# The shared expert as a stage of its own between mixer and experts, with the token sort spread over two of its batches

### What does this kernel compute?

```python
def gated_rmsnorm(y, z, w):
    x = y * silu(z)                                    # 1,024 columns
    return x * rsqrt(mean(x * x) + EPS) * w

def ffn(x):                                            # x: 4096 x 512
    scores = softmax(x @ gate_w.T)
    topk_w, topk_i = top_k(scores, 2)
    h = silu(einsum('nh,ehi->eni', x, w_gate)) * einsum('nh,ehi->eni', x, w_up)
    eo = einsum('eni,eih->enh', h, w_down)             # 8 experts
    y = sum_over_chosen(topk_w, eo)
    return y + (silu(x @ sw_gate) * (x @ sw_up)) @ sw_down   # shared expert

xn = layernorm(x)
s = gated_rmsnorm(ssd(conv(xn @ W_in)), z, norm_w) @ W_out
return x + s * silu(ffn(xn))
```

### What was edited?

The old sorting stage becomes a shared-expert stage. The mixer also stores its transposed normed tokens (high and low parts) in HBM, and in its last batch loads the shared expert's weights; at its end ScalarE makes their high and GpSimd their low parts. The new stage runs gate, up and down of the shared expert for all batches, stores the rows `shared_rows`, and sums the squares of y with matmuls of 2 columns where there were 128. The steps of the sort lie between the gate/up and down groups of batches 0 and 1. Expert 0's weights are split in batch 6. The expert stage also loads and splits W_out, at expert 1, and the first tile of y. The last stage has per tile 24 matmuls, the gather of two expert rows, and the combination with rows of x and `shared_rows`; psY is double. SBUF addresses are now laid out by hand.

```diff
 # mixer, SyncE: per batch, and in the last batch
+                    for i in range(2):
+                        sp.dma_start(xnT_dram[b, i], xnT[i][:, :, :].rearrange("p k l -> p (k l)").bitcast(F32)
+                                     ).then_inc(xnT_stored, 16)
+                    if last:
+                        wait_full(sp, b, f"p{PAIRS - 1}")
+                        load_shared(sp)
 # mixer, the end of ScalarE's and of GpSimd's program
+                act.wait_ge(ws_loaded, 16 * 5)
+                for part, cols in WS_PIECES:
+                    s.activation(ws[0][part, cols], ws_raw[part, cols], ACT.Copy).then_inc(ws_hi, 1)
...
+                for n, (part, cols) in enumerate(WS_PIECES):
+                    pool.wait_ge(ws_hi, n + 1)
+                    if n:
+                        pool.wait_ge(ws_lo, n)
+                    g.tensor_tensor(ws[1][part, cols], ws_raw[part, cols], ws[0][part, cols].bitcast(F32),
+                                    ALU.subtract).then_inc(ws_lo, 1)
+                pool.wait_ge(ws_lo, len(WS_PIECES))
 # shared-expert stage, TensorE
+                def gate_up(b, two, i, j):
+
+                    if j == 0 and not is_now(b, 0):
+                        pe.wait_ge(xT_loaded[i], (two + i) * 32)
+                    pe.wait_ge(hid_done, b * NJ + j + 1)
+                    for g in range(2 if j < SF else 1):
+                        m = 0
+                        for k in range(KH):
+                            for a, c in PARTS:
+                                ins = t_.matmul(psG[:, j % 2, g, :], ws[a][:, sw_cols(k, j, g)],
+                                                xT[i][c][:, k, :], start=(m == 0), stop=(m == 3 * KH - 1))
+                                m += 1
+                    ins.then_inc(gu_full, 1)
...
+                def squares(b, t):
...
+                    pe.wait_ge(yred_done, b * C + t + 1)
+                    t_.matmul(psQ[:, t, :], yred[:, t % 2, :], ones[:, 0:2], start=True, stop=True
+                              ).then_inc(sq_full, 1)
...
+                def batch(b, two, i):
+                    for j in range(1, NJ):
+                        gate_up(b, two, i, j)
+                        if is_now(b, 0) and j == 1:
+                            count()
+                        if j >= 2:
+                            squares(b, j - 2)
+                        if is_now(b, 1) and j <= 2:
+                            place(5 + j)
+                    if is_now(b, 0):
+                        place(0)
+                    if not is_now(b, B - 1):
+                        if i == 0:
+                            gate_up(b + 1, two, 1, 0)
+                        else:
+                            gate_up(b + 1, two + 1, 0, 0)
+                    if is_now(b, 0):
+                        place(1)
+                    for t in range(C):
+                        down(b, t)
+                        if is_now(b, 0):
+                            place(2 + t)
 # shared-expert stage, VectorE
+                def batch(b, two, i):
+                    for j in range(1, NJ):
+                        product(b, j)
+                        hidden(b, j - 1)
+                        if j == 1 and not is_now(b, 0):
+                            read_squares(b - 1)
+                        if j <= C:
+                            reduce_squares(b, j - 1)
+                        if is_now(b, 0):
+                            if j == 1:
+                                rank()
+                            elif j == 2:
+                                locate()
+                            elif j == 3:
+                                tiles()
+                                heat(0)
+                            elif j == 4:
+                                heat(1)
...
 # expert stage, ScalarE's split (VectorE makes wo[1] and the low part of y likewise)
+                    if isinstance(expert, int) and expert == 1:
+                        act.wait_ge(nw_loaded, 16)
+                        act.wait_ge(wo_loaded, 16)
+                        for k in range(XT):
+                            s.activation(wo[0][:, k, :], wo_raw[:, k, :], ACT.Copy, scale=nw_col[:, k:k + 1]
+                                         ).then_inc(wo_hi, 1)
+                        act.wait_ge(y_loaded[0], 16)
+                        s.activation(yT[0][0][:, :], y_raw[:, 0, :], ACT.Copy).then_inc(yT_hi, 1)
 # last stage, SyncE, per tile
+                        if not last:
+                            sp.wait_ge(yT_lo, i + 1)
+                            sp.dma_start(y_raw[:, t, :], y_dram[b + 1, t]).then_inc(y_loaded[t], 16)
+                        sp.wait_ge(res_done, i + 1)
+                        sp.dma_start(out_rows[i], xrow[t][:, :]).then_inc(res_stored[t], 16)
+                        if not last:
+                            sp.dma_start(moe[t][:, :], sh_rows[i + C]).then_inc(sh_loaded[t], 16)
+                            if t:
+                                next_x(t - 1)
 # last stage, GpSimd and VectorE, per tile
+                        if not last:
+                            pool.wait_ge(moe_done, b * C + t + 1)
+                            fetch(b + 1, t)
...
+                    for t in range(C):
+                        if not (last and t == C - 1):
+                            split_y(*after_tile(b, t))
+                            experts_part(*after_tile(b, t))
+                        combine(b, t)
```

More of the change, by code:

```diff
@@ L82, in program, with __init__, __call__, part @@
     xn_tok = xn_dram.rearrange("(b c p) h -> b p c h", b=B, p=P)
+    x_rows, out_rows = (d.rearrange("b (c p) h -> (b c) p h", p=P) for d in (x, out))
+    xnT_dram = nc.dram_tensor("xn_turned", (B, 2, P, H // P * L), F32).ap()
+    sh_dram = nc.dram_tensor("shared_rows", (N, H), F32).ap()
+    sh_rows = sh_dram.rearrange("(t p) h -> t p h", p=P)
+    SBUF_FROM, SBUF_TO = 16512, 229344
+    class Region:
+        def __init__(self, at, end):
+            self.at, self.end = at, end
+        def __call__(self, name, shape, dt=F32):
+            size = 4
+            for n in shape[1:]:
+                size *= n
+            at, self.at = self.at, self.at + -(-size // 32) * 32
+            if self.at > self.end:
+                raise ValueError(f"{name} does not fit: {self.at} of {self.end}")
+            return nc.alloc_sbuf_tensor_at(name, shape, dt, offset=at)
+        def part(self, size):
+            at, self.at = self.at, self.at + size
+            return Region(at, self.at)
     outer = ExitStack()
     with outer:
-        def keep(name, shape, dt=F32):
-            return outer.enter_context(nc.sbuf_tensor(name, shape, dt))
+        sbuf = Region(SBUF_FROM, SBUF_TO)
+        keep = sbuf.part(4544)
         ident = keep("ident", [P, P])
@@ L97, in program, with outer_sem @@
         const_made = outer.enter_context(nc.semaphore("const_made"))
-        y_stored = [outer.enter_context(nc.semaphore(f"y{i}_stored")) for i in range(2)]
+        weight = [keep(f"weight_{k}", [P, NT]) for k in range(TOP)]
+        row_of = [keep(f"row_of_{k}", [P, NT], U32) for k in range(TOP)]
+        token_of = keep("token_of", [P, NQ], U32)
+        first_pair = keep("first_pair", [P, E + 1], I32)
+        y_scale = keep("y_scale", [P, NT])
+        nw_col = keep("nw_col", [P, XT])
+        xnT_at = sbuf.part(2 * 4 * KH * L)
+        w_at = sbuf.part(2 * 4 * KH * (INNER + CONV))
+        free_at = sbuf.at
+        xnT = [xnT_at(f"xnT_{p}", [P, KH, L], F32R) for p in ("hi", "lo")]
+        SF = IS // P
+        NJ = SF + 1
+        HALF = P // 2
+        SK = 2 * IS
+        SGU = KH * SK
+        WSH = SGU + NJ * H
+        assert IS == SF * P + HALF
+        ws_at = Region(w_at.at, w_at.end)
+        ws = [ws_at(f"ws_{p}", [P, WSH], F32R) for p in ("hi", "lo")]
+        ws_raw = Region(ws_at.at - 4 * WSH, w_at.end)("ws_raw", [P, WSH])
+        def outer_sem(name):
+            return outer.enter_context(nc.semaphore(name))
+        y_stored = [outer_sem(f"y{i}_stored") for i in range(2)]
+        ws_loaded = outer_sem("ws_loaded")
+        ws_hi = outer_sem("ws_hi")
+        ws_lo = outer_sem("ws_lo")
+        every = slice(0, P)
+        WS_PIECES = (*((every, slice(k * SK, (k + 1) * SK)) for k in range(KH)),
+                     (every, slice(SGU, SGU + SF * H)), (slice(HALF, P), slice(SGU + SF * H, WSH)))
         stage = ExitStack()
         with stage:
-            def sb(name, shape, dt=F32):
-                return stage.enter_context(nc.sbuf_tensor(name, shape, dt))
+            sb = Region(free_at, SBUF_TO)
             def sem(name):
                 return stage.enter_context(nc.semaphore(name))
-            w_part = [sb(f"w_in_{p}", [P, KH, INNER + CONV], F32R) for p in ("hi", "lo")]
+            w_part = [w_at(f"w_in_{p}", [P, KH, INNER + CONV], F32R) for p in ("hi", "lo")]
             DL = 32
@@ L340, in _, with batch @@
                                  ).then_inc(rows_zeroed, 16)
```

(215 more changed lines are left out.)

694 lines of the change are left out of this document (278 added, 416 removed).

### Where does the old version spend its time?

How to read it: one execution, slowest core, us unless ns; L and a number is a source line. 1 busy time by engine, 2 the same in 40 slices (tenths; PEclk the granted TensorE clock), 3 DMA queues, 4 the chain that set the end, 5 groups by cost and what they waited for, 6 DMA issues and landing times. The chain is left out here.

```text
span 1972.4 us, 30802 instructions
## 1 busy us (share of the span) xinstructions
PE 1850.1 (94%) x10342; PEld 1517.5 (77%) x10343; DVE 1095.4 (56%) x1887; ACT 833.6 (42%) x1534; POOL 573.9 (29%) x586
## 2 busy tenths in 40 slices
PE   4999999999999995399999999998999999999998
PEld 3777777777878773398989898887777777777776
DVE  5777777768677779733323333342644544544544
ACT  3656474655646564144443443442222222222222
POOL 1344351615242435433223323332601001001000
PEclk9999999999999997599999999999999999999999
DMA  6020101011120204333133323334333233233232
GB/s 215 22 86 11 74 11 74 21 64 41 44 76 9 85 0 151 110 108 129 64 123 113 113 80 124 113 108 149 107 107 119 72 106 118 73 106 118 73 106 96
DMA packets 87059, 173.63 MB, mean 88 GB/s; under 512 B 17153, under 2 KB 31489, under 8 KB 86785
## 3 DMA queue, kind: packets, MB, share of 16 engines
q1 hardware_dynamic: 67056, 136.08, 19.4%
q0 software_dynamic: 11360, 37.23, 6.0%
q10 hardware_dynamic: 8624, 0.10, 0.2%
HBM read 116.75 MB, written 56.62 MB: 88 GB/s over the span
## 5 line engine op out<-in xcount | busy, mean ns | idle before, releaser
L1197 PE MATMUL psG<-xsT_hi,we_hi 128*128 128x256 f32 (+1 forms) x888 | 249.7, 281 | 1.5 <-DVE xsT_lo L1299 1.5
L1197 PE MATMUL psG<-xsT_hi,we_lo 128*128 128x256 f32 (+1 forms) x888 | 249.1, 281 | 0.0
L1197 PE MATMUL psG<-xsT_lo,we_hi 128*128 128x256 f32 (+1 forms) x888 | 249.0, 280 | 0.0
L363 PE MATMUL psD<-xnT_hi,w_in_hi 128*128 128x512 f32 x576 | 229.6, 399 | 0.0
L363 PE MATMUL psD<-xnT_hi,w_in_lo 128*128 128x512 f32 x576 | 228.0, 396 | 0.0
L363 PE MATMUL psD<-xnT_lo,w_in_hi 128*128 128x512 f32 x576 | 227.9, 396 | 0.0
L1306 DVE TENSOR_TENSOR hid<-psG,gate 128x256 f32<-128x256 f32 (+1 forms) x111 | 46.2, 422 | 295.0 <-ACT gate L1254 294.9
L295 POOL TENSOR_TENSOR seg_rhs_hi<-upto,dA_hi 128x1024 fp32r<-128x1024 f32 x64 | 135.8, 2143 | 243.1 <-DVE dA_lo L710 243.1
L666 DVE SCALAR_TENSOR_TENSOR acc<-psD,cw,acc 128x511 f32<-128x511 f32 (+2 forms) x240 | 168.5, 744 | 32.5 <-ACT acc L531 28.9
L1197 PEld LDWEIGHTS psG<-xsT_hi,we_hi 128*128 128x128 f32 (+1 forms) x888 | 159.8, 180 | 3.5 <-issue 1.9
L1197 PEld LDWEIGHTS psG<-xsT_lo,we_hi 128*128 128x128 f32 (+1 forms) x888 | 160.2, 180 | 1.6
(11 more groups left out here) (240 smaller groups left out, 4173.2 us busy)
## 6 DMA issues: line engine op xcount, KB each, us to landing
expert_rows<-eo SPq DMA_DIRECT2D x74, 256.0 KB, 2.6
y_raw<-mixer_y SPq DMA_DIRECT2D x36, 512.0 KB, 3.5
mixer_y<-ybuf SPq DMA_DIRECT2D x32, 512.0 KB, 2.6
xrow<-_attn_hidden_states_dram SPq DMA_DIRECT2D x9, 1024.0 KB, 5.4
c_xnrow<-xn_rows SPq DMA_DIRECT2D x9, 1024.0 KB, 6.3
room<-_attn_hidden_states_dram SPq DMA_DIRECT2D x34, 256.0 KB, 2.6
xn_rows<-xrow SPq DMA_DIRECT2D x8, 1024.0 KB, 4.7
out_dram<-room SPq DMA_DIRECT2D x32, 256.0 KB, 2.0
```

The source lines that it names most:

```text
L363: ins = t.matmul(dst, w[s][:, k, j * P:(j + 1) * P], xnT[m][:, k, :], start=(n == 0), stop=(n == 3 * KH - 1))
L1197: ins = t.matmul(psG[0:rows, j, g, 0:PAIR], we[slot][a][:, c0:c0 + rows], xsT[c][:, k, :], start=(m == 0), stop=(m == 3 * KH - 1))
```

### What were the times without the change?

| what | before |
|---|---|
| time, median of 3 runs | 1973.74 us (1973.01 to 1974.67) |
| profiled execution's own time | 1974.38 us |
| its span in the trace | 1972.4 us |
| TensorE (PE) busy | 1850.1 us, 94% |
| VectorE (DVE) busy | 1095.4 us, 56% |
| ScalarE (ACT) busy | 833.6 us, 42% |
| GpSimd (POOL) busy | 573.9 us, 29% |
| mean granted TensorE clock | 0.976 |
| moved by DMA | 173.63 MB, 88 GB/s over the span |
| TensorE's longest waits: for the one-hot tiles of the sort | 36.4 us |

### Faster or slower?

Faster: a run takes 1.7% less time than it did.

The changed kernel takes 1939.63 us (median of 4 runs, 1939.46 to 1940.84) against 1974.2 us before (4 runs, 1973.01 to 1975.47): ratio 0.9826, 95% interval 0.9809 to 0.9843. It is 34.6 us faster, where 48 had been forecast (1926 us, range 1905 to 1950).

A forecast was written before the change was run, and what follows sets the result against it. TensorE was taken to bound the kernel nearly everywhere except between mixer and experts. Savings of 77 us (53 from the gap) less 29 of costs, all estimates, gave net 48: 1926 us, range 1905 to 1950.

The forecast's parts named there:

- the gap: Between mixer and next stage: 74.5 us shrinks to about 21, saving 53, with about 19 for GpSimd's shared-weight subtractions.
- The step that failed: Shared stage's start: sort's matmuls 9 us, waits for the sort in batch 0 about 2, low clock 1.5.
- the sort's matmuls: Moved into the new shared-expert stage: still cost 9 us of TensorE time.
- waits "in batch 0": Shared stage, batch 0: TensorE waits about 2 us for the sort.
- the low clock after the gap: Start of the shared stage: TensorE's low clock costs 1.5 us.
- The risk in the last stage: Last stage: 1.84 MB a tile takes 5.2 us of 5.6, almost full; 5 to 20 us allowed as lost.
- The rival, transfers at 200 GB/s: Last stage: 9.2 us a tile, 115 us more over 32 tiles, about 2040 us; chance of slower 0.05.
- The experts began: Between shared stage and experts: a further stage start costs 6 to 7 us.
- The last batch drained: End of the shared stage: draining the last batch costs 3 us.
- The last stage's start: From last expert matmul to last stage: no transposes of its own, 9.3 us becomes perhaps 3, saving 6.
- W_out's preparation: At expert 1, on ScalarE and VectorE: costs about 6 us.
- The transposes and the square sums: Inside the old last stage's batches: dropping transposes saves 13 us, short square sums some 5.

### Why was the prediction right in direction and range, and which terms were off?

The main cause of the gain is the gap between the mixer's last matmul and the next stage's first: 74.5 us before, 21.2 after, 53.3 us saved. The prediction took about 21 us from GpSimd's subtraction rate; GpSimd's share ran from 749.7 to 771.2. That the sum came out so well is in part luck: the subtractions took 21.5 us where about 19 had been reckoned, but they began 0.9 us before the mixer's last matmul ended, and the stage followed 0.6 us after them where about 2 had been allowed. The sort, moved into the first two batches of the new stage, makes them 32.3 us too long, so gap and sort together net 21.0 us; the other large gains are the steady work (20.8) and the mixer (10.2), below.

One run says how much of this is owed to the spreading of the sort. With the whole sort put ahead of the shared stage the kernel still took 1943.67 us, 30 less than before. There the splitting of the shared weights and the sort follow each other in 55 us, and the 14 us start of the experts and the weights of expert 0 no longer belong to the gap. The spreading of the sort over two batches, as made, bought only about 4 us (1943.67 against 1939.63), hardly more than the spread of the runs.

**The step that failed is the price of the waits for the spread sort.** The prediction put 9 us for the sort's matmuls inside the new stage, about 2 for waits "in batch 0" and 1.5 for the low clock after the gap, 12.5 in all; measured is 32.3, by which the first two batches exceed the steady 50.15 us each. The sort's matmuls took 9.5 us and the low clock after the gap about 1.5, much as forecast. But there were three waits, of 2.7, 6.5 and 6.3 us, 14.6 more than steady batches have, and the low clock behind them cost about 6.5 more: 21 us where 2 had been put. In the 40 us with the two long waits (836 to 876) the granted clock is 0.74; right behind each of these two it is 0.50, TensorE's 1.2 GHz level, and it came back each time:

```profile
850.68:853.00 2.32, 2.32 (x10) 2.22 (x11) 0.00 (x0) 0.00 (x0) 0.00 (x0) 0.50 0.01 2
868.35:873.00 4.65, 4.65 (x12) 3.68 (x13) 0.00 (x0) 0.00 (x0) 0.00 (x0) 0.50 0.00 0
```

The mechanism was named, but looked for in batch 0, while two of the waits lie in batch 1. There TensorE's one-hot matmuls stand right behind a gate/up group, and VectorE makes their operand only after the product of that same group, about 6 us later. With these matmuls one group later, and nothing else changed, the kernel took 1922.03 us, 17.6 less. So the cause of these two waits, and of the low clock behind them, is the order of two programs.

**The risk in the last stage did not come.** 5 to 20 us were allowed for the transfers of 1.84 MB a tile. In the last stage of the changed kernel (VectorE's use of each tile's product; then a stretch with its granted clock, DMA share and GB/s):

```profile
1929.65 0.75 DVE L1844 SCALAR_TENSOR_TENSOR c_moe<-psY,y_scale,c_moe 128x512 f32<-128x512 f32 x1 [1.38 <-PE psY L1787]
...
1935.09 0.75 DVE L1844 SCALAR_TENSOR_TENSOR c_moe<-psY,y_scale,c_moe 128x512 f32<-128x512 f32 x1 [3.96 <-PE psY L1787]
```

```profile
1800.00:1850.00 50.00, 50.00 (x222) 41.46 (x221) 36.97 (x47) 15.33 (x19) 25.20 (x46) 1.00 0.96 351
```

A tile comes every 5.44 us, in this stretch TensorE is never idle, and the 16 DMA engines are busy for 96% at 351 GB/s: it fits, barely. The Trainium skill's page "DMA: Bandwidth & Descriptors", section "Specifications", gives about 358 GB/s as the limit of one core's share of HBM. The 351 lie below it, but at the start of its shared stage the same kernel moved 394 GB/s for 10 us, so no run shows that this figure bounds the last stage, and the measurement decides:

```profile
774.00:784.00 10.00, 10.00 (x43) 8.19 (x43) 2.83 (x6) 1.56 (x3) 0.00 (x0) 0.96 1.01 394
```

The rival, transfers at 200 GB/s and a kernel of 2040 us, fell with the 351 measured. What the last stage did lose is 8.7 us at its start (182.8 against 32 x 5.44): the second tile of y is split only behind the first tile's gathered rows in ScalarE's and VectorE's order, and TensorE waits 6.3 us for it. This is read from the trace and was not tried.

**The smaller terms.** The experts began 4.8 us after the shared stage (6 to 7 forecast). The last batch drained 5.1 us too long (3). The last stage's start saved 6.9 (6). W_out's preparation shows as a wait of 9.1 us at expert 1, and the experts as a whole are 3.7 longer (6). Not foreseen were 5.9 us in batch 6, where expert 0's weights are split. The timeline there, of GpSimd, VectorE and TensorE:

```profile
1114.77 8.46 POOL L1111 TENSOR_TENSOR we_lo<-we_raw,we_hi 128x3840 fp32r<-128x3840 f32 x1 [230.32 <-ACT we_hi L1226]
...
1117.56 6.21 DVE L1267 TENSOR_TENSOR s_hidT_lo<-s_hid,s_hidT_hi 128x512 fp32r<-128x512 f32 x1
...
1125.79 0.36 PE L1154 MATMUL s_psR<-ones,s_yred 128*128 128x2 f32 x2 [4.07 <-DVE s_yred L1273]
```

A subtraction that takes VectorE 0.68 us elsewhere took 6.21 beside GpSimd's of 8.46: it ended at 1123.77, 0.54 us after GpSimd's. The reduced squares come behind it in VectorE's order, and TensorE idled for 4.07 us. The Trainium skill's page "SBUF — State Buffer", section "SBUF: two separate sides", says that the two share a port pair which whoever starts first holds for the whole instruction; the trace agrees with it. That moving GpSimd's part elsewhere would save the 5.9 us was not tried.

**An unforeseen gain covered much of the miss.** The mixer became 10.2 us shorter without a change to its matmuls. Its 512-column matmuls came every 0.227 us and no longer every 0.2324, because its two operands now lie at SBUF addresses that differ by a multiple of 512 bytes. The kernel before, with 128 bytes put between W_in and the tokens and nothing else, took 1966.21 us against 1974.52 and ended its mixer at 751.9. In the shared and the last stage the step fell likewise, from 0.2333 to 0.2278 us in 1,056 gate/up matmuls, from 0.233 to 0.228 in 576 of down and from 0.233 to 0.227 in 768 of the projection, about 13 us by these steps. By the kernels' layouts the two operands' remainders by 512 bytes were 32 apart there before and are equal now, which fits; that the addresses are the cause there too was not tried. Without the mixer's 10.2 us the kernel would stand near 1950, the edge of the range, and without these 13 as well near 1963, outside it (estimates by subtraction): that the time fell into the range is in part luck.

**The transposes and the square sums brought less than forecast.** They and the shorter step together show as 20.8 us: 596.1 us of last stage against 8 x 50.15 + 32 x 5.44 steady. So the two alone brought about 7, not the 18 forecast. The transposes inside the batches had taken 13.1 us, as reckoned (13). The short square sums saved nothing that the rows show, where 5 had been put: a gate/up group with one took 5.82 us before and takes 5.69 now, each about 0.2 above its 24 steps. And each batch now has a wait that the old stage had not, seen here in batch 2:

```profile
936.32 0.38 PE L1154 MATMUL s_psR<-ones,s_yred 128*128 128x2 f32 x2 [0.89 <-DVE s_yred L1273]
```

The last square sum of a batch stands behind a gate/up group of half length, 12 matmuls, and VectorE's reduced squares come 0.89 us after that group's end, 7.1 us over eight batches. This too is read from the trace and was not tried.

The sum, then: 10.2 (mixer), 53.3 (gap), 20.8 (steady work), 6.9 and 2.6 (last stage's start, tail) are 93.8 saved; 43.3 (shared stage over its steady pace), 8.7 (last stage over its own), 4.8 and 3.7 (experts) are 60.5 given back: net 33.3, as the spans differ.

### What carries over to other kernels?

Work spread into a stage to hide it is hidden only where its producer runs ahead of its consumer in both engines' orders: write the two orders side by side and leave the consumer one group behind, as moving two one-hot groups by one place brought 17.6 us. Judge a gap by what must stand in it: here 21 of 74.5 us. And when a kernel's buffers are laid out anew, read the matmul step from start times in stages that the change does not touch; otherwise an effect of addresses is booked as one of the schedule.

### What did the runs show of the hardware that had not been expected?

The step of back-to-back float32r matmuls of 512 columns depends on where the two operands lie against each other in SBUF. In the mixer, where stationary operands start at multiples of 512 bytes from their tile and moving ones at multiples of 2,048, the remainders by 512 of the tiles' addresses (weights and tokens) gave:

| kernel | weights | tokens | step, us | mixer end, us |
|---|---|---|---|---|
| before | 0 | 384 | 0.2324 | 760.8 |
| before, all tiles 64 bytes further | 64 | 448 | 0.2325 | 758.9 |
| before, tokens below the weights, 128 bytes between | 128 | 0 | 0.2324 | 761.2 |
| before, 128 bytes ahead of the tokens | 0 | 0 | 0.2270 | 751.9 |
| before, at the changed kernel's addresses | 64 | 64 | 0.2269 | 751.0 |
| changed | 64 | 64 | 0.2269 | 750.7 |

In these six kernels equal remainders give 0.227 us, unequal ones 0.232, 2.4% more; neither the order of the tiles nor their common shift changes the step. A difference of 256 was not tried, so the period may be 256 as well as 512, and other shapes weren't either. Why it is so stays open. The Trainium skill's page "TensorE: Matmul & The Clock Gate", section "Step-by-step: what each phase is for", says that loading the next tile's weights takes no SBUF read bandwidth from the running matmul. The measured step does depend on where the two operands lie, and the measurement decides; whether the loading is the reason isn't shown.
